# Attention scores on four quadrants of TensorE's array instead of two row halves

### Which function is being tuned?

```python
qf = _features(q, omega, quad_nodes, quad_weights)   # (B, 16 heads, T, 64 features)
kf = _features(k, omega, quad_nodes, quad_weights)
def step(carry, inp):                                # over chunks of 128 tokens
    kv_state, k_state = carry
    q_ch, k_ch, v_ch = inp
    kv_prod = jnp.einsum('bhtf,bhtd->bhtfd', k_ch, v_ch)
    kv_cur = jnp.cumsum(kv_prod, axis=2) + kv_state[:, :, None]
    k_cur = jnp.cumsum(k_ch, axis=2) + k_state[:, :, None]
    ctx = jnp.einsum('bhtf,bhtfd->bhtd', q_ch, kv_cur)
    den = jnp.maximum(jnp.einsum('bhtf,bhtf->bht', q_ch, k_cur), 1e-06)
    return ((kv_cur[:, :, -1], k_cur[:, :, -1]), ctx / den[..., None])
```

### What does the change do?

For the first of the four pairs of a group (j = 0) the matmuls stay as they were, with 128 keys. For the other three, each matmul becomes two with 64 keys each, whose results go to the lower and the upper 64 partitions of the same bank. A score group has 14 matmuls in place of 8. Nothing else is changed.

```diff
--- before.py
+++ after.py
@@ -955,8 +955,13 @@
                         if j == 0:
                             bank_free(n, a)
                         part = slice(FD * odd, FD * (odd + 1))
-                        ins = mm(ring[n % RING][:, j * P:(j + 1) * P], feat[part, p, 1, tok], feat[part, p, 0, tok],
-                                 start=True, stop=True)
+
+
+                        keys = P // 2 if j else P
+                        for low in range(0, P, keys):
+                            ins = mm(ring[n % RING][low:low + keys, j * P:(j + 1) * P],
+                                     feat[part, p, 1, c * P + low:c * P + low + keys], feat[part, p, 0, tok],
+                                     start=True, stop=True)
                         if j == 3:
                             ins.then_inc(ring_filled[n % RING], 1)
```

### Where does the old version spend its time?

One profiled execution on the slowest core, in us unless ns is written; L12 is line 12 of the kernel. 1 busy time (PEld: TensorE's weight loads), 2 busy tenths in 40 slices (PEclk: granted clock), 3 DMA queues, 4 the chain that ended last, 5 costly groups with the idle time before them and its releaser, 6 DMA issues.

```text
span 1441.7 us, 35812 instructions
## 1 busy us (share of the span) xinstructions
PE 1374.8 (95%) x14208; PEld 889.3 (62%) x14208; DVE 1006.9 (70%) x2272; ACT 588.2 (41%) x1028; POOL 299.9 (21%) x542
## 2 busy tenths in 40 slices
PE   4599999999999999999999999999999999999987
PEld 2565757667575665757567575665757566575654
DVE  4877676767767676676767767686676777767663
ACT  1526154361623526163362614535163362615420
POOL 4412040310404013040300404022040401304010
PEclk8799999999999999999999999999999999999999
DMA  4000010000100000000010000000000010100000
GB/s 117 16 2 16 3 30 2 2 30 2 30 2 10 23 2 30 3 30 2 2 31 2 30 2 30 3 2 30 2 30 2 1 31 2 30 2 16 2 15 15
DMA packets 23482, 22.78 MB, mean 16 GB/s; under 512 B 4648, under 2 KB 22952, under 8 KB 23336
## 3 DMA queue, kind: packets, MB, share of 16 engines
q1 hardware_dynamic: 23072, 20.45, 4.6%
q10 hardware_dynamic: 264, 0.00, 0.0%
HBM read 12.06 MB, written 8.39 MB: 14 GB/s over the span
## 4 chain that ended last, share of the span: by engine, by line
PE 84%; DVE 7%; ACT 5%; issue 2%; DMA 1%; POOL 0%; ACTq 0%; DVEq 0%; SPq 0%; POOLq 0%
PE fring L910 29%; PE ring L868 10%; PE ring L958 9%; PE fring L922 8%; PE o_ps L987 5%; PE ring L939 5%; PE ring L1015 4%; PE s_ps L1005 3%; PE o_ps L992 3%; PE ring L968 3%; PE fring L894 2%; ACT feat L492 2%; ACT feat L505 2%; PE o_ps L894 1%; PE s_ps L894 1%
## 5 line engine op out<-in xcount | busy, mean ns | idle before, releaser
L910 PE MATMUL fring<-h,w 128*128 128x512 f16 x2048 | 465.2, 379 | 0.0
L910 PEld LDWEIGHTS fring<-h,w 128*128 128x128 f16 x2048 | 193.2, 98 | 228.4
L663 DVE TENSOR_TENSOR probs<-ring,causal 128x512 f32<-128x512 f32 x256 | 163.0, 678 | 139.0 <-PE ring L958 139.0
L367 POOL TENSOR_TENSOR rn_t<-rn 128x64 f32<-128x64 f32 x96 | 28.1, 292 | 982.4 <-DVE ssq L652 977.4
L615 DVE SCALAR_TENSOR_TENSOR h<-fring,h 128x512 f16<-128x512 f32 x192 | 131.2, 690 | 112.9 <-ACT h L436 111.2
L436 ACT ACTIVATE h<-fring 128x512 f16<-128x512 f32 x192 | 114.0, 594 | 205.7 <-PE fring L910 186.9
L868 PE MATMUL ring<-wqkv_sb,xT 128*128 128x512 f32 (+1 forms) x512 | 179.2, 498 | 4.4 <-DMA bqkv_sb<-in_bqkv 2.6
L958 PE MATMUL ring<-feat 64*128 64x128 f32 x2048 | 150.5, 286 | 19.8 <-ACT feat L505 10.1
L958 PEld LDWEIGHTS ring<-feat 64*128 64x128 f32 x2048 | 125.9, 188 | 37.5 <-issue 26.9
L769 DVE TENSOR_SCALAR feat<-ring,cst 128x512 f32<-128x512 f32 x128 | 97.8, 805 | 66.3 <-PE ring L939 66.3
L868 PEld LDWEIGHTS ring<-wqkv_sb,xT 128*128 128x128 f32 x512 | 94.1, 193 | 80.8 <-issue 71.4
(11 more groups left out here) (121 smaller groups left out, 1796.1 us busy)
## 6 DMA issues: line engine op xcount, KB each, us to landing
x_land<-in_x SPq DMA_DIRECT2D x16, 512.0 KB, 5.4
out<-y SPq DMA_DIRECT2D x16, 512.0 KB, 3.7
h<-in_k SPq DMA_DIRECT2D x1, 1024.0 KB, 8.1
wqkv_sb<-in_Wqkv SPq DMA_DIRECT2D x1, 768.0 KB, 6.4
h<-in_k SPq DMA_DIRECT2D x1, 512.0 KB, 5.9
bqkv_sb<-in_bqkv SPq DMA_DIRECT2D x1, 384.0 KB, 7.5
om<-in_omega SPq DMA_DIRECT2D x16, 16.0 KB, 3.6
wout_sb<-in_Wout SPq DMA_DIRECT2D x1, 256.0 KB, 2.5
```

The source lines that it names most:

```text
L663: tt(probs[:, 2 * half + odd, :, :], ring[n % RING][:, :].rearrange("p (h t) -> p h t", h=4), causal[:, :].unsqueeze(1).to_broadcast([P, 4 ...
L910: ins = mm(fring[n % F_RING][:, :], w1[:, k, m * P:(m + 1) * P], h0[:, k, part, :], start=(k + part == 0), stop=(k == HT - 1 and part == 1))
```

### How long did it take before?

| what | value |
|---|---|
| median of 3 runs | 1443.95 us (1442.78 to 1444.1) |
| profiled execution, its own time | 1443.38 us |
| its span | 1441.7 us |
| TensorE matmul busy | 1374.8 us, 95% |
| TensorE weight load busy | 889.3 us, 62% |
| VectorE busy | 1006.9 us, 70% |
| ScalarE busy | 588.2 us, 41% |
| chain that ended last, TensorE's share | 84% |
| the same, its line 958 (scores) | 9% |

### What did the forecast say?

The prediction took TensorE to bound the kernel in the attention part; streaming saves nothing and a second change of tile shape per score group adds 19 to 26 us: 1443.95 + 21 = 1465 us, range 1445 to 1490.

### Faster or slower?

The edit cost 1.2% of the run time.

The changed kernel took 1461.84 us (1459.27 to 1462.47, 4 runs) against 1444.03 us for the kernel before on the same chip (1442.78 to 1445.61): 17.8 us more, a ratio of 1.0119 with a 95% interval of 1.0107 to 1.0131.

The account below looks back on a forecast made before the run.

Parts of the forecast that it names:

- TensorE bounds the stage, so added time in a group is added to the kernel: Attention part of each batch: one unbroken run of matmuls on TensorE, so time added to a score group counts 128 times.
- The exception that was named: First score group of a batch: its added time perhaps does not count, as TensorE waits for exponentials behind it anyhow.
- the predicted 21 us: All score groups: time added by a second change of tile shape in each, 19 to 26 us over 112 to 128 groups.
- Streaming saves nothing: Score group: moving columns per quadrant stay 128, so it stays at 8 rounds, 0.87 us, even with four quadrants together.
- The worst case of the prediction: Split score matmuls: quadrants sharing rows don't overlap, 6 more rounds, 0.65 us a group, near 1530 us; no separate chance given.
- One more change of shape costs 0.17 to 0.20 us, 21 us in all: Inside each score group: a second change, 64 by 128 to 64 by 64, priced by idle times of today's weight loads.
- The passes of the split matmuls, 27 ns apart, leave no slack: Six split matmuls of a group: 24 passes in 0.65 us, 27 ns each, as fast as today's fastest tiled passes.
- The way to a faster kernel that was named: Score group: column split costs no drain, narrow tiles make entry and exit cheaper by up to 0.1 us each; faster 0.08.
- The 1431 us given for this case: Whole kernel: time forecast if the column split costs no drain and narrow tiles make group entry and exit cheaper.

### Why was the prediction right?

The main cause: TensorE's tile shape is changed once more inside each score group (the eight score multiplications between two other blocks of work), from 64 rows by 128 columns to quadrants of 64 by 64, and that costs TensorE 0.15 us each time, in a stage in which it waits for no other engine. A group went from 1.09 to 1.24 us; with the last of its four pairs alone in quadrants, again one change of shape, it took 1.25 us and the kernel 1462.19 us; with two alternating pairs in quadrants, three changes, 1.60 us and 1502.96 us; with the groups of chunks 1 to 3 in quadrants throughout, no change inside, 1.03 us and 1441.68 us. The time follows the number of changes of shape, not that of matmuls.

- **TensorE bounds the stage, so added time in a group is added to the kernel: right.** Once the loop runs steadily, a sequence takes 87.00 us in place of 85.97 us, 1.04 us more, which is seven groups of 0.15 us, or 16.6 us over sixteen sequences. The exception that was named, the first group of a sequence, is there: TensorE's wait for ScalarE's exponentials, ahead of the second group, fell by 0.14 us a time, and the first group's added time went into it. 17.8 us were measured. The 1.2 us beyond the 16.6 us come from nothing in the prediction: the profile of the changed kernel had a granted clock of 0.78 from 73 to 91 us, and that of the kernel before 0.95. With the same shapes and only the waits for free banks placed one matmul earlier the clock was 0.95 there, and the profiled span was 16.4 us longer than before the change. So a little of the agreement with the predicted 21 us is luck of the clock.
- **Streaming saves nothing: right.** A round is the time in which all tiles in use pass 128 query columns once, 0.11 us. Two row halves already filled the array, and each quadrant still moves 128 query columns, so a group stays at eight rounds. With quadrants alone in a group it took 1.03 us, eight rounds and 0.16 us for the way in. The Trainium skill, "TensorEngine Tiling (Array Packing)", Key Properties, says that different tiles can load weights and multiply in parallel. The trace agrees: up to 12 matmuls and 8 loads were in flight with quadrants, up to 6 and 4 with row halves. The worst case of the prediction, quadrants on the same rows taking turns, did not occur.
- **One more change of shape costs 0.17 to 0.20 us, 21 us in all: right in kind, mis-sized.** It cost 0.15 us, and the kernel 17.8 us more. The prediction took the price from the weight loads' idle time at other changes, from full tiles to tiles of 128 by 32 (0.17 us) and from those to row halves (0.20 us). Inside the group the loads idled 0.12 us and the change cost 0.15 us, so the idle time is not the price. Going back to row halves is dearer: one change there and one back cost 0.35 us. The Trainium skill, same page and section, says that a change of tiling mode drains TensorE. The trace agrees in the main: no weights are loaded for 0.12 us, and the quadrants' loads start 0.20 us after the start of the first pair's last matmul, which as recorded takes 0.27 us to its modelled end.
- **The passes of the split matmuls, 27 ns apart, leave no slack: no cost of it was seen.** With ten matmuls a group and one inner change of shape the kernel took 1462.19 us, with fourteen 1461.84 us.
- **The way to a faster kernel that was named, no drain at the inner change and narrow tiles that make the way into a group and out of it cheaper: half true.** A group that is all quadrants is 0.06 us shorter than one that is all row halves. That the change between the two costs no drain is false. (The 1431 us given for this case are 0.1 us a group; 0.1 us for each of the two ways would be 26 us, 1418 us.) So the gain of narrow tiles, 96 x 0.06 = 5.8 us, could be had only where the first pair was split too, as it was tried in chunks 1 to 3. Against it stood the 32 groups of chunk 0, which kept their inner change of shape, about 0.15 us each or 4.8 us at most. A sequence then took 85.79 us, against 85.97 us before the change; the kernel as a whole ended 1.9 us under the one before, with an interval that reaches no difference (0.9981 to 1.0).

### What carries over to other kernels?

Each change of TensorE's tile shape inside a score group costs 0.15 to 0.2 us here, more than a whole round of f32 passes over 128 columns (0.11 us). Count changes of shape before counting matmuls, and keep a block in one shape from its first matmul to its last. Splitting the stationary side of matmuls whose tiles already fill the array saves no streaming; what it saved here was 0.06 us on the way into a block, and only where the whole block was in the narrow shape. To see what a change costs in a loop, compare the distance from one iteration to the next: it leaves out the start, where here the granted clock differed between executions.

### What was not expected of the hardware?

- The price of a change of shape depends on where it leads: 0.15 us to quadrants of 64 by 64, and about 0.20 us to row halves of 64 by 128. The latter is worked out: a group with three changes, two to quadrants and one back, took 1.60 us, one with a single change 1.25 us, so one change each way costs 0.35 us.
- The time from the start of the old shape's last matmul to the start of the new shape's first weight load was 0.20 us in both directions at a granted clock of 1.00, and 0.35 us at one of 0.50.
- A block of 64 by 64 tiles has a shorter way in than one of 64 by 128: 1.03 against 1.09 us for the same eight rounds. The idle time ahead of the first load is 0.20 us in both, so it is not that. The first weight load takes 129 ns with quadrants and 182 ns with row halves, and the second matmul pass starts 0.16 us after it in the one and 0.21 us in the other. So the trace puts the whole difference at the first load, which nothing hides, both on the way into a group and at a change inside it; no run changed the width of the first load alone.
